# The output bias of an attention layer: added to the residual rows on GpSimd, or taken into the projection on TensorE

**Trace summary.** One profiled execution on the slowest core, in us unless ns is written; L12 is line 12 of the kernel. 1 busy time (PEld: TensorE's weight loads), 2 busy tenths in 40 slices (PEclk: granted clock), 3 DMA queues, 4 the chain that ended last, 5 costly groups with the idle time before them and its releaser, 6 DMA issues.

```text
span 3071.4 us, 81801 instructions
## 1 busy us (share of the span) xinstructions
PE 2569.5 (84%) x21905; PEld 2069.6 (67%) x21905; DVE 2591.0 (84%) x11585; ACT 2483.6 (81%) x11137; POOL 2221.5 (72%) x4328
## 2 busy tenths in 40 slices
PE   4688888888888898888898988888888888875886
PEld 3466767777666677776777767766766767654776
DVE  1699999999999999999999989999999989853443
ACT  1999999999989999999899999998999989821111
POOL 3457777777777777777777777777777777745665
PEclk8799999999999999999999999999999999887998
DMA  2001011010100101000101010011000000006895
GB/s 62 10 24 20 21 25 25 19 25 20 24 20 21 25 19 25 24 19 21 25 21 24 20 24 23 17 25 25 21 23 20 24 16 21 14 11 172 221 226 125
DMA packets 184208, 119.02 MB, mean 39 GB/s; under 512 B 100304, under 2 KB 175244, under 8 KB 183724
## 3 DMA queue, kind: packets, MB, share of 16 engines
q1 hardware_dynamic: 149356, 94.33, 11.3%
q0 software_dynamic: 34368, 19.34, 4.0%
HBM read 66.81 MB, written 33.40 MB: 33 GB/s over the span
## 4 chain that ended last, share of the span: by engine, by line
POOL 24%; ACT 21%; DVE 17%; issue 17%; PE 13%; DMA 5%; SPq 2%; POOLq 1%; DVEq 0%; ACTq 0%
ACT JK L857 16%; POOL X L653 7%; POOL slot_token L672 4%; DMA out<-E,X 3%; DVE LIST L1120 3%; PE bank L1699 2%; DVE JD L1058 2%; POOL slot_token L695 2%; ACT E L845 2%; DVE S L1045 2%; DVE PR L1237 2%; POOL out L782 2%; PE bank L1633 2%; DVE X L1110 1%; SPq L415 1%
## 5 line engine op out<-in xcount | busy, mean ns | idle before, releaser
L857 ACT ACTIVATE JK<-S,thr 128x165 f32<-128x165 f32 x2688 | 1121.2, 421 | 74.2 <-POOL thr L615 56.7
L672 POOL DMA_INDIRECT slot_token<-TOKI,SLOT x512 | 545.5, 1065 | 221.9 <-issue 188.5
L653 POOL TENSOR_SCALAR X<-S,nt 128x165 f32<-128x165 f32 x1344 | 584.4, 453 | 77.5 <-DVE LIST L1120 68.4
L845 ACT ACTIVATE E<-bank,nb 128x165 f32<-128x165 f32 x1344 | 517.6, 407 | 48.8 <-DVE S L1045 34.7
L857 ACT ACTIVATION_READ_ACCUMULATOR JK<-S,thr 128x1 f32 x2688 | 508.1, 189 | 0.0
L1237 DVE SCALAR_TENSOR_TENSOR PR<-S,TV,E 128x165 f32<-128x165 f32 x1344 | 457.0, 393 | 0.0
L1045 DVE TENSOR_SCALAR_CACHE_REDUCE S<-bank 128x165 f32<-128x165 f32 x1344 | 362.2, 318 | 73.1 <-PE bank L1630 31.5
L1120 DVE MAX8 LIST<-X 128x8 f32<-128x165 f32 x1344 | 351.3, 316 | 5.8
L1630 PE MATMUL bank<-KZ,QA 128*128 128x165 f32 x1408 | 263.8, 332 | 96.6 <-DMA QB<-QT 84.8
L1630 PEld LDWEIGHTS bank<-KZ,QA 128*128 128x128 f32 x1408 | 217.6, 202 | 124.6 <-DMA QB<-QT 103.1
L1110 DVE TENSOR_TENSOR X<-X,flip 128x495 int32<-128x495 int32 x448 | 297.3, 665 | 0.0
(11 more groups left out here) (214 smaller groups left out, 6583.1 us busy)
## 6 DMA issues: line engine op xcount, KB each, us to landing
S<-in_w_gate SPq DMA_DIRECT2D x64, 192.0 KB, 3.2
S<-in_w_up SPq DMA_DIRECT2D x64, 192.0 KB, 3.8
E<-in_w_down SPq DMA_DIRECT2D x64, 192.0 KB, 4.4
x_rows<-X SPq DMA_DIRECT2D x64, 160.0 KB
H<-in_txt SPq DMA_DIRECT2D x64, 128.0 KB
QA<-QT SPq DMA_DIRECT2D x512, 10.3 KB
QB<-QT SPq DMA_DIRECT2D x512, 10.3 KB
out<-OT SPq DMA_DIRECT2D x64, 128.0 KB
```

What stands on the lines that cost most here:

```text
L653: last = pool.tensor_scalar(X[n % DEEP][:, t % GROUP, :], S[r % 2][:, t, :], nt[r % 2][:, t:t + 1], DOWN, ALU.add, ALU.mult)
L672: pool.indirect_dma_start(slot_token, bass.IndirectOffsetOnAxis(SLOT[r % 2][:, 0, k:k + 1], 0), TOKI[r % 2][:, :], None, bounds_check=SLOT ...
L845: act.activation(E[r % 2][:, t, :], chunks(bS[g % 3], GROUP, T)[:, t % GROUP, :], ACT.Exp, bias=nb[:, t:t + 1], scale=-1.0, accum_out=sz[: ...
L857: act.activation(JK[:, t % 4, :], S[r % 2][:, t, :], ACT.Sign, bias=(t0, t1)[n][:, t:t + 1], scale=-1.0, accum_out=(c0, c1)[n][:, t:t + 1] ...
```

**Starting point.**

- time, median of 3 runs: 3070.5 us (3067.19 to 3071.71)
- profiled execution's own time, its span: 3073.11 us, 3071.4 us
- busy: PE, DVE, ACT, POOL: 84%, 84%, 81%, 72%
- busy from 400 to 2400 us: PE, DVE, ACT, POOL: 1746.75, 1863.79, 1839.43, 1545.19 us of 2000
- mean granted TensorE clock from 400 to 2400 us: 0.96
- chain that ended last, by engine: POOL 24%, ACT 21%, DVE 17%, issue 17%, PE 13%, DMA 5%

**Task.**

```python
h = jnp.concatenate([h, txt], axis=1)
h = h + attn(layernorm(h), W_qkv, b_qkv, W_out, b_out)      # attn ends in: out @ W_out.T + b_out
h = h + ffn(layernorm(h), router, w_gate, w_up, w_down, ws_gate_up, ws_down)
```

**Patch.** TensorE starts the projection's sum with a product of one row of ones (`ONES[0:1, :]`, 1x128) and the bias row (`BO[0:1, :]`, 1x256), for each of the two chunks of rows. `H` is left as it was. GpSimd's two additions go, with their wait, and the semaphore counts are lowered by two.

```diff
-        s_fg, FG = sem("s_fg"), 6
+        s_fg, FG = sem("s_fg"), 4
...
-            def front_bias(b, r):
-
-                pool.wait_ge(s_fd, FD * b + 5)
-                pool.tensor_tensor(H[r][:, 0, :], H[r][:, 0, :], BO[:, :], ALU.add).then_inc(s_fg, 1)
-                pool.tensor_tensor(H[r][0:IMG, 1, :], H[r][0:IMG, 1, :], BO[0:IMG, :], ALU.add).then_inc(s_fg, 1)
...
-                pool.wait_ge(s_fg, FG * b + 5)
+                pool.wait_ge(s_fg, FG * b + 3)
...
-                if has(i + 1):
-                    front_bias(i + 1, (r + 1) % RING)
...
                 for c in range(2):
                     lo = IMG if c == 0 else 0
+                    pe.matmul(chunks(bX, 2, D)[:, c, :], ONES[0:1, :], BO[0:1, :], start=True, stop=False)
                     for k in range(KC):
                         last = pe.matmul(chunks(bX, 2, D)[:, c, :], CT[:, k, lo:lo + P], WO[:, k, :],
-                                         start=(k == 0), stop=(k == KC - 1))
+                                         start=False, stop=(k == KC - 1))
```

**Effect.** New time over old: 1.0291, so slower.

The kernel with the change took 3161.61 us (median of 9 runs, 3147.12 to 3174.44); the kernel before took 3069.65 us (10 runs, 3065.01 to 3076.72). The ratio is 1.0291, with a 95% interval of 1.0270 to 1.0312: 92 us slower by the medians. The forecast of 3075 us and its range both missed.

A forecast was written before the change was run, and what follows sets the result against it. No engine bounds the image stage alone; the chain passes between VectorE, ScalarE and GpSimd. 9 us gained from the additions and 14 us lost to the products made it 5 us slower: 3075 us, range 3050 to 3096.

The forecast's parts named there:

- Where the chain passes: Image stage: no engine bounds the time alone, the chain passes between VectorE, ScalarE and GpSimd; only pieces on it count.
- What goes: GpSimd's two additions per image, 93 us in all, mostly absorbed as longer waits; 6 images on the chain, 9 us gained.
- What comes: TensorE's projection: four more passes, an estimated 1.2 us per image, on the chain in 12 images, 14 us lost.
- The strongest way to the other side: GpSimd gets ahead, ScalarE's counts start earlier, a third of 93 us gained, products hide in TensorE's idle time: near 3045 us.

**Why the prediction was wrong.**

Forecast were 3075 us; measured were 3161.61 us against 3069.65 us, a ratio of 1.0291 (1.0270 to 1.0312).

**The main cause.** The bias products of one row, among projection products of 128 rows, bring TensorE's granted clock down from 2.4 to 1.2 GHz in the middle of the projection, where VectorE waits for its result. Between VectorE's handing over the context tile CT and its taking the projection's result into the tile HM, the clock was below full in 40 of 56 images, against 13 before, and VectorE's waiting for the projection grew from 17.8 to 157.5 us. With the bias product made of 128 rows (identity times the bias tile, same place, passes and columns) the ratio was 1.0028 and the clock down in 9 of 56. With more columns on top of that, so that at the full clock the stretch was as long as with one row (3.49 against 3.53 us), it was 1.0024 and 7 of 56. So at the same length 2.66%, some 82 us, lie between a product of one row and one of 128, and they go with the clock, not with the length. In other words, of the loss by the ratios (0.9944 without additions and products, 1.0024 with the length of 128 rows, 1.0291 with one row), GpSimd's relief gives back some 17 us, the length costs some 25 us and the row of ones 82 us more. The kernel of that length had a better clock than the one before (0.99 against 0.96 from 400 to 2400 us; 0.94 with the change), so the last two are not prices at one and the same clock.

Right ahead of the projection TensorE had as little to do in one of these kernels as in the other: it was busy 0.51 of the 4 us before CT's end with the change, 0.49 with 128 rows, 0.50 with them made longer and 0.50 with the additions removed and no product. So that isn't what tells them apart: the clock fell in most images only where the products behind it had few rows.

**Where the chain passes (held in part).** The prediction said that no engine bounds the image stage alone and that only a piece on the chain counts. That held for GpSimd. It failed where it took the chain's shares from before as fixed: the projection was to stay on the chain in two images of eleven, but once it was longer VectorE waited for it in 64 of 64. The trace before could have warned of that. HM started without waiting for the projection in 48 of 64 images, so its slack couldn't be read from the waits. It had to be read from how long the projection took beside VectorE's own work between CT and HM: eight passes of 1.99 us against 2.35 us of VectorE's work, at the full clock. HM started 0.30 us behind the last pass, and the change made the passes 1.45 us longer.

**What goes (right in kind, too small).** GpSimd's two additions were priced at 93 us, of which 9 us were to come through, as the rest turns into longer waits. With the additions removed and no product in their place the kernel gained 0.56% (ratio 0.9944, 0.9920 to 0.9968), 17 us. Absorption was the right mechanism: GpSimd's wait for ScalarE's exponentials, in 2000 us, was 31.6 us before, 31.3 us with the products added and the additions kept, 91.5 us with the change and 108.3 us with the additions removed and no product. With the products there, the removal gave nothing that could be measured (1.0285 with the additions kept, 1.0233 to 1.0337; 1.0291 without).

**What comes: this is the step that failed.** It said: four more passes, an estimated 1.2 us an image, in 12 images, 14 us; and "a single row of ones should stream as long as a full one". The clock was left out, and so was VectorE's wait in the other images. That the stretch from CT to HM grew by just 1.2 us at the full clock (2.35 to 3.53 us) was luck. The estimate was half of a projection of 2.49 us, which had run in part at the lower clock (0.72 on average); at the full clock eight passes took 1.99 us and half of that is 1.0 us. The four one-row passes made the twelve 1.45 us longer than the eight, and VectorE's own work hid 0.26 us of it. Four passes of 128 rows cost 0.87 us, and 0.6 us of the stretch (2.95 us). The rest is that the weight load is held back 0.33 us at each change between one row and 128. The Trainium skill, "TensorE: Matmul & The Clock Gate", section "Why this matters for your kernels", says that a single product of 32 rows takes the same time as one of 128. The trace agrees for the two passes by themselves, at the projection's start: 0.69 us with 32 rows, 0.69 us with one and 0.70 us with 128. The price lies at the changes around them.

The same page, section "What's actually happening", ties the clock to how busy TensorE has been of late. The trace agrees in so far as the clock of the kernel with the change fell behind a thin stretch: in one image TensorE was busy 2.04 of the 4 us ahead of the projection. But the profile's busy share doesn't tell one row from 128. In that image it was 1.00 in the microsecond in which the clock fell to 0.82 and in the next, at 0.50, and with 128 rows, behind stretches as thin, the clock stayed up in 47 of 56.

**The strongest way to the other side** was that GpSimd gets ahead and a third of its 93 us comes through, near 3045 us (a third of 93 us off 3070.5 us is 3039.5 us). The removal alone shows that the relief is half of that third, 17 us, and the products did not hide in TensorE's idle time. The rival that counted, a lower clock, had no place in the forecast, although the chain before showed the same eight passes once at 2.49 and once at 3.52 us. These are the two in the kernel before (stretch, length, busy PE, PEld, DVE, ACT, POOL with counts, granted clock, DMA share, GB/s):

```profile
1811.41:1813.90 2.49, 2.49 (x10) 1.80 (x9) 1.46 (x5) 2.49 (x13) 1.61 (x3) 0.72 0.02 0
1890.98:1894.50 3.52, 3.52 (x10) 2.39 (x10) 2.40 (x8) 3.52 (x19) 2.54 (x5) 0.55 0.02 3
```

What the lower clock costs in an image could be read ahead of the change; how often it would come could not.

**Slack at HM.** Making the stretch 1.15 us longer at the full clock, with products of 128 rows, cost 25 us over 64 images (1.0024 against 0.9944 for the removal alone; some 14 to 35 us by the intervals), a third of the 74 us that it adds. Some is taken out of VectorE's later wait for the scale `brs` (36.0 to 12.5 us), and some may be what the better clock gave back, which wasn't separated. With one row in place of 128, at the same length, there was no such relief: 72 us more of waiting came with 82 us of time.

**Still open.** Products of 32 rows did nearly the same as those of one (1.0229, 35 of 56 images), so it isn't the single row. Whether the clock falls for the rows left empty or for the pauses of 0.33 us at the changes wasn't separated, as the two came together in every run. How much of the 82 us is the slower projection and how much is TensorE's other work at the lower clock is open too.

**What to carry to other kernels.**

Price a product by the shape of its neighbours too: here one with 1 or 32 rows, put between products of 128, held back the weight loads on both sides by 0.33 us, and the clock came down behind it in most images. Where a bias has to enter on TensorE, an identity of 128 rows times a bias tile with all rows alike gives the same sum, and here cost 0.28% where a row of ones cost 2.91%; issued ahead of the wait that matters, even the row of ones cost only 0.19%. None of these is faster than the additions on GpSimd that they replace. Before adding work to an engine because it has idle time, look at how much later its result may come there: waits of zero tell nothing of the slack. Here the first 1.15 us an image came through by a third, and what the clock added came through whole.

**What the runs showed of the hardware.**

- The granted clock fell from 1.00 to 0.50 at 1610.63 us with TensorE's matmul row busy 1.00 in that microsecond, behind 4 us in which it was busy 2.04 us and the start of a projection with one-row products. It was below full in 40 and 44 of 56 projections with one-row products, in 35 with 32 rows, and in 9 and 7 with 128 rows, whose projections had as many passes or more.
- At a change between products of one or 32 rows and of 128, the next weight load started 0.33 us after the last one had ended; between the projection's products of 128 rows there was no such pause, and four passes of 256 columns took 0.86 us (992.78 to 993.64 in the weight loads shown above), 0.215 us each. The change of rows is not the only place for it: behind the projection with 128 rows throughout, the load of weights of 128 rows and one column started after 0.33 us as well (at 995.25).
- A longer projection of full rows raised the mean clock: from 400 to 2400 us it was 0.96 before, 0.97 with the additions removed and no product, 0.98 with the 128-row product, 0.99 with the longer one, and 0.94 with one row.
